# A gated cross-attention and expert layer on one core: the layer-norm statistics of x move from DVE's first to its second quarter of the attention step

### What is the reference?

```python
def _layernorm(x, axis=-1, eps=1e-05):
    m = jnp.mean(x, axis=axis, keepdims=True)
    v = jnp.var(x, axis=axis, keepdims=True)
    return (x - m) / jnp.sqrt(v + eps)
...
    # x, ctx_1024: (64, 128, 256) float32
    x = x + jnp.tanh(g_xattn[0]) * _L0_xattn_ref(_layernorm(x, axis=-1), ctx_1024, ctx_1024, ...)
    x = x + jnp.tanh(g_ffn[0]) * _L0_ffn_ref(_layernorm(x, axis=-1), ...)
```

### What does the change do?

In DVE's step, the statistics of x for sequence `t + 5` stood ahead of `minima(t, 1)` and their moments behind it. Both now stand one quarter later: the statistics behind the low half of `xT` and ahead of `routing(1)` and `minima(t, 2)`, the moments behind `minima(t, 2)`. The instructions and their waits are the same; only their places in DVE's program differ.

```diff
-                if has(t + 5):
-                    n = t + 5
-                    dve.wait_ge(s_x_in_done, 16 * (n + 1))
-                    norm_stats(n, 0, x_in[:, 1 - par, :], s_ln1_stat, s_ln1_mv)
                 if has(t):
                     minima(t, 1)
-                if has(t + 5):
-                    norm_moments(t + 5, 0, s_ln1_stat, s_ln1_mv, s_ln1_shift)
 
                 if has(t - 1):
                     p_low(t - 1, 3)
...
                     dve.tensor_tensor(xT[:, 1 - par, LO, :, :], T_ps[:, :].rearrange("p (k q) -> p k q", q=P),
                                       xT[:, 1 - par, HI, :, :], ALU.subtract).then_inc(s_xT_lo, 1)
+                if has(t + 5):
+                    n = t + 5
+                    dve.wait_ge(s_x_in_done, 16 * (n + 1))
+                    norm_stats(n, 0, x_in[:, 1 - par, :], s_ln1_stat, s_ln1_mv)
                 routing(1, part, g, r)
                 if has(t):
                     minima(t, 2)
+                if has(t + 5):
+                    norm_moments(t + 5, 0, s_ln1_stat, s_ln1_mv, s_ln1_shift)
```

### What did one profiled run look like?

The page is one execution under the profiler, slowest core; times in us unless marked ns, Lnnn a source line. Parts: engine busy times, 40 slices in busy tenths (PEclk is TensorE's granted clock), DMA queues, the critical chain, the costliest instruction groups (busy, mean ns, idle before and its releaser), DMA issues.

```text
span 2913.8 us, 63178 instructions
## 1 busy us (share of the span) xinstructions
PE 2750.1 (94%) x21424; PEld 1803.6 (62%) x21424; DVE 1878.2 (64%) x3589; ACT 1811.1 (62%) x3756; POOL 2011.6 (69%) x1994
## 2 busy tenths in 40 slices
PE   5888888888599999999999999999999999999998
PEld 4666666666366666666666666666666666666665
DVE  4899999898555555555555555556555555555554
ACT  4888888888455555555555555555555555555553
POOL 5888888887366666666666666666666666666666
PEclk7999999998699999999999999999999999999999
DMA  4656766564265655656566656566665665666664
GB/s 92 129 124 120 123 124 128 116 124 103 76 133 126 127 132 121 133 127 127 130 123 133 127 126 128 125 132 128 126 128 126 130 130 125 127 127 127 133 125 80
DMA packets 455869, 358.41 MB, mean 123 GB/s; under 512 B 224128, under 2 KB 390016, under 8 KB 455552
## 3 DMA queue, kind: packets, MB, share of 16 engines
q1 hardware_dynamic: 381824, 287.23, 38.2%
q0 software_dynamic: 73728, 67.14, 20.6%
HBM read 228.43 MB, written 75.50 MB: 104 GB/s over the span
## 4 chain that ended last, share of the span: by engine, by line
PE 73%; ACT 0%; POOL 0%; DVE 0%; issue 0%; POOLq 0%
PE Y_ps L42 23%; PE G_ps L42 23%; PE V_ps L42 23%; PE X_ps L1129 4%; PE sel_ps L1170 0%; ACT X L1199 0%; POOL out_dram L1334 0%; ACT W L1199 0%; POOL U L1344 0%; DVE Y L1274 0%; DVE pick L1262 0%; POOLq L1333 0%
## 5 line engine op out<-in xcount | busy, mean ns | idle before, releaser
L1344 POOL TENSOR_TENSOR U<-u,U 128x512 f16<-128x512 f32 x512 | 642.3, 1254 | 643.3 <-ACT U L1199 643.3
L1334 POOL DMA_INDIRECT out_dram<-Y,slot_row x512 | 804.7, 1572 | 85.6 <-issue 83.3
L1199 ACT ACTIVATE X<-X_ps 128x512 f16<-128x512 f32 x500 | 298.8, 598 | 821.0 <-PE X_ps L1129 821.0
L1249 DVE SCALAR_TENSOR_TENSOR W<-w_raw,W 128x1024 f16<-128x1024 f32 x384 | 470.4, 1225 | 490.8 <-ACT W L1199 490.8
L42 PE MATMUL Y_ps<-W,U 128*128 128x256 f16 x6144 | 754.0, 273 | 1.7 <-POOL U L1344 1.7
L42 PE MATMUL G_ps<-X,W 128*128 128x512 f16 x3072 | 747.4, 379 | 2.4 <-ACT X L1199 2.4
L42 PE MATMUL V_ps<-X,W 128*128 128x512 f16 x3072 | 747.9, 379 | 0.0
L42 PEld LDWEIGHTS Y_ps<-W,U 128*128 128x128 f16 x6144 | 601.0, 98 | 173.3 <-issue 2.0
L42 PEld LDWEIGHTS V_ps<-X,W 128*128 128x128 f16 x3072 | 300.9, 98 | 363.4 <-issue 1.7
L42 PEld LDWEIGHTS G_ps<-X,W 128*128 128x128 f16 x3072 | 290.6, 98 | 254.2 <-ACT X L1199 2.7
L1302 DVE SCALAR_TENSOR_TENSOR u<-V_ps,sg 128x512 f32<-128x512 f32 x512 | 351.4, 686 | 145.0 <-PE V_ps L42 142.9
(11 more groups left out here) (138 smaller groups left out, 2668.6 us busy)
## 6 DMA issues: line engine op xcount, KB each, us to landing
w_raw<-in_w_dram SPq DMA_DIRECT2D x384, 512.0 KB, 3.7
x_in<-in_x_dram SPq DMA_DIRECT2D x64, 128.0 KB, 2.2
c_in<-in_ctx_dram SPq DMA_DIRECT2D x64, 128.0 KB, 2.6
x_res<-in_x_dram SPq DMA_DIRECT2D x64, 128.0 KB, 2.3
out_dram<-x SPq DMA_DIRECT2D x64, 128.0 KB, 2.0
out_dram<-Y,slot_row POOLq DMA_INDIRECT x512, 3.8
QT<-QS SPq DMA_TRANSPOSE x64, 3.3
KT<-KS SPq DMA_TRANSPOSE x64, 3.3
```

Of the source, the lines that this page charges most:

```text
L1199: return act.activation(out, in_, ACT.Copy, scale=scale)
L1249: return dve.scalar_tensor_tensor(out=out, in0=in_, scalar=scale, in1=hi, op0=ALU.mult, op1=ALU.subtract)
L1334: pool.indirect_dma_start(out=out_rows, out_offset=bass.IndirectOffsetOnAxis(ap=slot_row[:, i % 2, t:t + 1], axis=0), in_=Y[:, t, :], in_o ...
L1344: pool.tensor_tensor(U[:, i % 2, LO, f, :], u32[:, f % 2, :], U[:, i % 2, HI, f, :], ALU.subtract).then_inc(s_u_lo, 1)
```

### How long did it take before?

| What | Value |
|---|---|
| Median of 3 runs | 2913.96 us (2911.26 to 2915.03) |
| The profiled execution's own time | 2915.65 us |
| Its span in the trace | 2913.8 us |
| Busy over the span: PE, DVE, ACT, POOL | 94%, 64%, 62%, 69% |
| 73 to 400 us (attention), of 327 us: PE, DVE, ACT, POOL busy | 283.9, 296.6, 287.3, 277.8 us; granted clock 0.97 |
| 460 to 740 us (attention), of 280 us: PE, DVE, ACT, POOL busy | 238.2, 250.0, 231.7, 223.1 us; granted clock 0.91 |
| 800 to 2914 us (experts), of 2114 us: PE, DVE, ACT, POOL busy | 2099.4, 1213.0, 1178.7, 1404.4 us; granted clock 1.00 |

### What happened to the run time?

Run time went up by 0.53%.

The changed kernel takes 2927.93 us (median of 6 runs, 2925.42 to 2929.6) against 2912.75 us before (median of 6 runs, 2907.59 to 2916.3). The ratio is 1.0053, with a 95% interval of 1.004 to 1.0065: about 15 us slower.

What follows compares the result with a forecast made beforehand. DVE, running almost without gaps in a loop with PE and ACT, was taken to bound the attention phase; about 64 steps losing 0.14 us each add 9 us, giving 2923 us, range 2910 to 2933 us.

Steps and rivals of the forecast that it cites:

- the sum: Attention phase: about 64 steps times a mean net loss of 0.14 us, 9 us; expert phase unchanged.
- what the move adds behind xT's low half: DVE in attention steps: statistics 0.34 us plus moments 0.09 us, 0.43 us added where nothing can swallow a delay.
- the net loss of 0.14 us per step: Attention phase: estimated mean between the cases of DVE's lateness at xT; 64 times 0.14 is 9 us.
- steps that lose 0.43 us: Attention steps where DVE comes just in time for ACT's high half of xT: loss up to 0.43 us each.
- steps that lose nothing: Attention steps where DVE is later at xT by more than 0.43 us; if most are, about 2908 us.
- what is won ahead of the low half: DVE before xT's low half: only 0.22 of 0.43 us can be won in the step shown, plus x_in's wait.
- the wait for x_in's load: DVE in the attention phase: 2.8 us in 280 us, about 6 us in all, removed by the later place.
- the wait for ACT: DVE waiting for ACT's high half of xT: takes back part of the x_in wait that is removed; no size given.
- the step that the forecast shows: One attention step: DVE starts 0.25 us after ACT's high half, 0.22 us can be won, about 0.21 us lost.
- the loop that the forecast had described: Attention step: DVE's h, P's low half, PE's next x, ACT's high half, DVE's low half; 6.65 us to h, 0.33 waiting.

### Why was the prediction right in its direction and size, and wrong in its reason?

The words used here: the attention phase goes through the sequences in steps, the heads of a step in four quarters. DVE takes the low half of xT, the transposed x, early in a step, and h, the second layer norm, at its end. Some steps carry rounds of the router's top-64 search; they are called rounds steps. Half-clock time is (1 - granted clock) x 2 x length, summed over the steps 3 to 60.

The forecast was 2923 us, slower, with a range of 2910 to 2933 us; 2927.93 us was measured, against 2912.75 us before. The direction and the range held, but the loss came from another place than the sum said. That the number came out near is luck: the loss that was summed is not there, and a loss that was not in the sum took its place.

**Right: what the move adds behind xT's low half, and that nothing there takes it up.** The forecast put 0.43 us of statistics and moments behind the low half. In rounds steps at full clock, the stretch from the low half to h was 6.65 us in 17 of 21 steps before (6.97 or 6.98 us in the other four) and 7.05 us in all 12 after, 0.40 us more.

**Wrong: the net loss of 0.14 us per step, 9 us in all.** It was taken as a mean between steps that lose 0.43 us and steps that lose nothing. Measured, all of it is won back ahead of the low half. In both kernels TensorE's waits were filled with matmuls that nobody reads, so that the granted clock was 1.00 from 73 to 700 us. There the stretch behind the low half grew from 6.95 to 7.32 us over the steps 3 to 60, and the stretch ahead of it, from h to the low half, fell from 3.82 to 3.45 us. These steps took 624.64 us without the change and 624.67 us with it, and the kernels 2906.73 and 2906.64 us.

The term that was mis-sized is what is won ahead of the low half, and in it the wait for x_in's load. The forecast put this wait at about 6 us in all, and took part of it as lost again in the wait for ACT. It was worth 8.9 us from 73 to 730 us before the change, 10.2 us in the kernel before with TensorE's waits filled, and nothing with the change. The 10.2 us over 58 steps are 0.18 us of the 0.37 us won per step. In the kernels without fill the stretch from h to the low half came to 3.33 us in rounds steps at full clock. Before, it was 3.47 us in the 13 such steps without a wait for x_in, so 0.13 us was won there, less than the 0.22 us of the step that the forecast shows; and 3.92 us in the 8 with such a wait, so 0.58 us was won. In the steps before the router's rounds begin, where that wait was 0.27 to 1.01 us in eight steps of nine, the change made the step shorter, 10.14 against 10.35 us.

**Missed: the clock of TensorE.** This is the main cause of the 15 us, and the forecast had no term for it. The half-clock time in the attention steps 3 to 60 went from 44.1 to 98.5 us, and the steps with half clock from 14 to 29. In the changed kernel a rounds step takes 11.65 us with half clock and 10.38 us at full clock, and the 24 rounds steps alone grew from 250.0 to 264.4 us. With the clock held by the filled waits in both kernels, the whole difference was gone. With four such matmuls put only ahead of the fourth quarter's weighing of V (the product of P and V), the changed kernel took 2914.58 us in place of 2927.93 us, and its half-clock time was 35.1 us.

How the change lowers the clock, as far as it was shown: DVE reaches the low half of P in the fourth quarter later, so in nine of 12 rounds steps at full clock TensorE waits there 0.36 us, where it had not waited at all in 17 of 21. This wait stands right ahead of 0.38 us before the router's first product and 0.61 us for the next step's low half of P. TensorE's whole idle time in such a step stayed the same (1.32 and 1.30 us). Here is one fall of the clock in the changed kernel, in TensorE's timeline and then in windows around it.

```profile
274.12 0.39 PE L517 MATMUL S_ps<-KT,QT 64*128 64x128 f16 x4
275.20 0.46 PE L42 MATMUL small_ps<-V,PT 128*128 128x17 f16 x12 [0.68 <-DVE PT L823]
276.03 0.49 PE L42 MATMUL T_ps<-hT,rw 128*128 128x128 f16 x6 [0.37 <-DVE L L988]
276.54 0.73 PE L526 MATMUL PT_ps<-ident,Pr 128*128 128x128 f32 x4
277.20 0.60 PE L517 MATMUL S_ps<-KT,QT 64*128 64x128 f16 x4
...
278.47 1.46 PE L42 MATMUL vo_bank<-WT,xT 128*128 128x256 f16 x6
```

```profile
272.00:276.00 4.00, 2.87 (x45) 2.12 (x43) 3.87 (x11) 4.00 (x12) 2.18 (x3) 1.00 0.68 169
277.00:287.00 10.00, 9.67 (x70) 6.92 (x69) 7.91 (x21) 7.85 (x24) 8.03 (x13) 0.50 0.69 117
```

TensorE waits 0.68 and 0.37 us, one behind the other, and behind them the granted clock is 0.50, which is 1.2 GHz of 2.4, for 10 us. The Trainium skill (TensorE: Matmul & The Clock Gate, Part 1: The HAM clock gate) says that the throttled clock is the default and activity releases it. The runs agree in so far as filling waits raised the clock of the changed kernel from 73 to 700 us, from 0.92 to 0.97 with the four matmuls and to 1.00 with the larger waits filled. At half clock the six matmuls that project V take 1.46 us instead of 0.83 us. What the half clock costs goes through the loop that the forecast had described, from h over the low half of P, TensorE and ACT's high half of xT to DVE's low half. The transposes reach ACT later, DVE waits for ACT's high half of xT (1.32 us in some rounds steps with half clock, 0.27 us at full clock), and with the statistics gone from the first quarter it has less to do meanwhile; that this makes the changed kernel lose more at half clock is argued, not shown.

**Left open.** Filling either of two waits of TensorE raised the clock: a fill at the start of the step alone cut the half-clock time of the changed kernel from 98.5 to 30.2 us, and one ahead of the fourth quarter's weighing alone to 35.1 us. So the runs show that the half clock is the cause and that filling the new wait is enough to undo the loss. One doubt is that the fill itself lengthened the rounds steps of the kernel before, from 10.35 us at full clock to 10.53 us, and could hide a small cost; without fill, such steps differ by 0.03 us (10.35 and 10.38 us). The runs do not show that the new wait's place is what brings the clock down: the same amount of waiting elsewhere was not tried, and the kernel before was not run with the four matmuls alone. A series of waits much like the one above, 0.36, 0.37 and 0.61 us, passed at a granted clock of 1.00 from 397 to 401 us in the changed kernel. Nor is half-clock time alone a measure of the loss: with the moments alone moved it was 62.2 us, and no difference in time can be told (ratio 1.0006, 0.9995 to 1.0018).

### What carries over to other kernels?

When work moves within a loop whose engines all run near their limit, ask first what it adds and wins on the loop at full clock, and then where TensorE's waits come to lie. A change that leaves the full-clock step alone can still cost 0.5%, as here, when it moves short waits next to each other and the clock falls behind them. Read the granted clock step by step in both traces before a loss is put down to the engine that was changed. To test it, fill the waits with matmuls that nobody reads, in both kernels; here that made even the kernel before 0.4% faster (0.996, 0.9946 to 0.9974).

### What did the runs show of the hardware that was not expected?

The clock fell behind waits of a few tenths of a microsecond each. In the changed kernel with a fill at the start of the steps alone it fell after a stretch in which TensorE was busy 1.01 of 2.00 us, without a single idle time above 0.62 us in it. Such waits did not lose it each time, as the stretch from 397 to 401 us in the changed kernel shows, and what decides it the runs do not show. Once fallen, it fell again in the next steps: in the changed kernel the clock was 0.86, 0.83, 0.75, 0.82, 0.76 and 0.85 in six steps on end (19 to 24) before a step at 1.00 came, and much the same in the steps 35 to 40; in the kernel before, no such series was longer than three steps (0.87, 0.94 and 0.76 in the steps 27 to 29).
